# Another order of the blocks on every engine of a fused token, attention and int8 kernel

**Profile.** The page is one execution under the profiler, slowest core; times in us unless marked ns, Lnnn a source line. Parts: engine busy times, 40 slices in busy tenths (PEclk is TensorE's granted clock), DMA queues, the critical chain, the costliest instruction groups (busy, mean ns, idle before and its releaser), DMA issues.

```text
span 97.5 us, 2095 instructions
## 1 busy us (share of the span) xinstructions
PE 89.4 (92%) x682; PEld 82.5 (85%) x682; DVE 79.8 (82%) x217; ACT 75.5 (77%) x151; POOL 60.6 (62%) x105
## 2 busy tenths in 40 slices
PE   5999979999999999299999999999999799999960
PEld 5988789999859998299999999999999469879940
DVE  4282997799599999992989599999999999899680
ACT  1407966999898979984899999786689999898520
POOL 3000035985273747964279999981866896999930
PEclk9999999999999999999999999999999999999999
DMA  2999996599899999999979899982000033010374
GB/s 51 292 311 347 275 244 256 135 319 303 171 200 192 193 240 232 208 235 326 227 188 303 165 215 240 236 159 57 8 30 3 3 108 114 0 36 0 108 231 157
DMA packets 8137, 17.35 MB, mean 178 GB/s; under 512 B 855, under 2 KB 4799, under 8 KB 8127
## 3 DMA queue, kind: packets, MB, share of 16 engines
q0 software_dynamic: 2880, 10.49, 47.5%
q1 hardware_dynamic: 4815, 6.47, 21.4%
q10 hardware_dynamic: 432, 0.27, 1.3%
HBM read 14.81 MB, written 2.41 MB: 177 GB/s over the span
## 4 chain that ended last, share of the span: by engine, by line
PE 57%; DVE 19%; DMA 9%; issue 5%; POOL 4%; ACT 2%; POOLq 0%; DVEq 0%; ACTq 0%
DMA x_low<-x_dram 9%; PE h_ps L923 8%; PE h_ps L927 7%; PE h_ps L925 7%; PE h_ps L907 7%; DVE convT L798 5%; PE h_ps L1018 5%; DVE stats L717 4%; PE uvg_ps L989 3%; PE h_ps L1014 3%; PE acc_ps L1074 2%; PE xt_ps L973 2%; PE uvg_ps L1067 2%; PE xt_ps L1074 2%; DVE amax L828 2%
## 5 line engine op out<-in xcount | busy, mean ns | idle before, releaser
L923 PE MATMUL h_ps<-w_high,x_high 128*128 128x256 f32 x112 | 33.7, 301 | 2.4 <-DMA x_low<-x_dram 1.8
L927 PE MATMUL h_ps<-w_high,x_low 128*128 128x256 f32 x112 | 31.3, 279 | 0.0
L925 PE MATMUL h_ps<-w_low,x_high 128*128 128x256 f32 x112 | 31.3, 279 | 0.0
L409 POOL TENSOR_TENSOR rstd<-mv,exponent 128x2 f32<-128x2 f32 (+2 forms) x21 | 18.6, 916 | 16.0 <-DVE mv L720 16.0
L923 PEld LDWEIGHTS h_ps<-w_high,x_high 128*128 128x128 f32 x112 | 21.1, 188 | 3.3 <-ACT x_sb L653 2.1
L925 PEld LDWEIGHTS h_ps<-w_low,x_high 128*128 128x128 f32 x112 | 21.1, 188 | 0.2
L927 PEld LDWEIGHTS h_ps<-w_high,x_low 128*128 128x128 f32 x112 | 21.1, 188 | 0.0
L717 DVE BATCH_NORM_STATS2 stats<-h_ps 128x6 f32<-128x256 f32 (+1 forms) x36 | 13.8, 419 | 3.6 <-PE h_ps L1027 2.9
L798 DVE SCALAR_TENSOR_TENSOR convT<-xnT,conv_minus,convT 128x255 f32<-128x255 f32 (+1 forms) x24 | 13.3, 605 | 0.1
L445 POOL DMA_DIRECT2D x_low<-x_dram x10 | 9.1, 935 | 5.4 <-ACT x_low L541 5.4
L541 ACT ACTIVATE x_low<-x_high 128x1024 fp32r<-128x1024 f32 x10 | 10.6, 1062 | 0.7 <-DMA x_high<-x_dram 0.6
(11 more groups left out here) (121 smaller groups left out, 189.6 us busy)
## 6 DMA issues: line engine op xcount, KB each, us to landing
x_high<-x_dram POOLq DMA_DIRECT2D x10, 512.0 KB, 5.6
x_low<-x_dram POOLq DMA_DIRECT2D x10, 512.0 KB, 7.8
x_sb<-x_dram SPq DMA_DIRECT2D x4, 512.0 KB, 9.2
out_dram<-fin SPq DMA_DIRECT2D x8, 256.0 KB
x_sb<-x_dram SPq DMA_DIRECT2D x3, 256.0 KB, 4.2
par_sb<-par_dram SPq DMA_DIRECT2D x1, 325.0 KB, 8.8
txt_sb<-txt_dram SPq DMA_DIRECT2D x1, 308.0 KB
out_dram<-fin SPq DMA_DIRECT2D x4, 77.0 KB
```

The source lines that it names most:

```text
L409: nc.gpsimd.tensor_tensor(out_ap, var_ap, exponent[0:out_ap.shape[0], 0:out_ap.shape[1]], ALU.pow).then_inc(done, 1)
L923: nc.tensor.matmul(h_of(g)[:, t, :], x_high[:, g % RING, kc, at], w_high[:, kc, :], start=(kc == 0 and t == 0), stop=False, skip_group_che ...
L925: nc.tensor.matmul(h_of(g)[:, t, :], x_high[:, g % RING, kc, at], w_low[:, kc, :], start=False, stop=False, skip_group_check=True)
L927: last = nc.tensor.matmul(h_of(g)[:, t, :], x_low[:, g % RING, kc, at], w_high[:, kc, :], start=False, stop=(kc == KC - 1), skip_group_che ...
```

**Starting point.**

| quantity | value |
|---|---|
| median of 3 runs (97.6, 99.67, 99.58) | 99.58 us |
| profiled execution: its span | 97.5 us |
| TensorE busy | 89.4 us (92%) |
| VectorE, ScalarE, GpSimd busy | 79.8, 75.5, 60.6 us |
| moved by transfers | 17.35 MB, 178 GB/s |
| chain that ended last | TensorE 57%, VectorE 19%, transfers 9% |

**Task.**

```python
h = einsum('bhid,oi,od->bho', x, weighted_sum, weight)      # x: 4 x 512 x 256 x 4
h = concatenate([h, txt], axis=1)                            # 4 x 589 x 256
n = layernorm(h)
hid = relu(n @ gate_w1 + gate_b1); gate = sigmoid(hid @ gate_w2 + gate_b2)
glob = gate * (n @ U_w) * cumsum(n @ V_w, axis=1)
h = h + conv3(n, conv_w) + glob @ out_w + out_b
n = layernorm(h)
q_lhs, lhs_scale = round_to_int8(n, per row); q_rhs, rhs_scale = round_to_int8(rhs, per column)
h = h + (q_lhs @ q_rhs) * lhs_scale * rhs_scale
```

**Change tried.** Nearly every place in the tables is another one, on all engines, those of the rhs fold and of the text branch too. The helpers for rings and slots are written for any set of groups and give the same buffers as before. Three waits are added: the text's put and the token matmuls of groups 4 to 7 wait for the centred copy as well, and the warming matmuls wait for the last gates.

```diff
 GROUP_AT = dict(
-    stats=(2, 6, 13, 23, 31, 40, 50, 57),
+    stats=(0, 7, 13, 22, 30, 42, 51, 57),
-    rstd=(0, 4, 8, 15, 21, 32, 41, 44),
+    rstd=(0, 5, 9, 14, 22, 32, 44, 46),
-    norm=(4, 12, 21, 34, 46, 58, 71, 76),
+    norm=(2, 12, 21, 32, 49, 60, 72, 76),
-    turn=(209, 353, 433, 577, 705, 833, 1009, 1017),
+    turn=(113, 337, 449, 561, 721, 833, 1010, 1018),
-    move=(6, 15, 27, 36, 49, 61, 73, 79),
+    move=(4, 16, 26, 36, 52, 62, 74, 79),
-    hidden=(241, 371, 497, 625, 755, 865, 1014, 1020),
+    hidden=(305, 371, 497, 594, 753, 865, 1015, 1020),
...
-    chip_high0=(-1, 1, 5),
-    chip_high1=(-1, 2, 7),
-    chip_low0=(-1, 1, 5),
-    chip_low1=(-1, 3, 7),
-    cast=(-1, -1, -1, 1, 3, 7, 14, 20),
-    negate0=(-1, -1, -1, 11, 20, 26, 43, 50),
-    add0=(-1, -1, -1, 5, 9, 13, 23, 30),
-    negate1=(-1, -1, -1, 14, 23, 35, 45, 56),
-    add1=(-1, -1, -1, 6, 11, 18, 24, 35),
+    chip_high0=(-1, 1, 6),
+    chip_high1=(-1, 3, 7),
+    chip_low0=(-1, 2, 5),
+    chip_low1=(-1, 3, 6),
+    cast=(-1, -1, -1, 1, 3, 8, 13, 19),
+    negate0=(-1, -1, -1, 9, 15, 30, 45, 50),
+    add0=(-1, -1, -1, 4, 7, 15, 21, 27),
+    negate1=(-1, -1, -1, 11, 23, 31, 46, 56),
+    add1=(-1, -1, -1, 6, 11, 18, 24, 33),
 )
...
-TXT_AT = dict(turn=337, hidden=354, gates=369, stats=4, uv=12, norm=10, move=13, relu=16, sigmoid=18, rstd=2)
-RHS_AT = dict(turn=370, low=0, round=11, out=14, fold=22, fold_low=55, high=0, fold_high=63)
-DIAG_AT = 3
-WARM_AT = {1038: 7}
+TXT_AT = dict(turn=306, hidden=338, gates=369, stats=4, uv=12, norm=10, move=14, relu=17, sigmoid=19, rstd=2)
+RHS_AT = dict(turn=370, low=1, round=8, out=18, fold=20, fold_low=39, high=0, fold_high=41)
+DIAG_AT = 5
+WARM_AT = {1030: 7}
...
+                act.wait_ge(xc_ready, read)
...
+                    pe.wait_ge(xc_ready, read)
...
                     pe.wait_ge(xnT_ready, GROUPS)
+                    pe.wait_ge(gate_ready, B)
                     keep_warm(xt_ps[:, 0:P], WARM_AT[place])
```

More of the change, by code:

```diff
@@ new lines @@
+    rstd=(0, 5, 9, 14, 22, 32, 44, 46),
[3 more added lines that the diff above has]
+    hidden=(305, 371, 497, 594, 753, 865, 1015, 1020),
+    relu=(13, 20, 33, 39, 57, 66, 78, 81),
+    sums=(9, 15, 26, 28, 44, 50, 60, 64),
+    gates=(-1, 401, -1, 625, -1, 897, -1, 1021),
+    sigmoid=(-1, 22, -1, 44, -1, 67, -1, 84),
+    gated=(-1, 10, -1, 20, -1, 40, -1, 53),
+    high=(24, 25, 47, 48, 69, 70, 87, 88),
@@ L53 @@
+    low=(17, 21, 34, 35, 55, 56, 67, 69),
+    mid=(8, 18, 27, 38, 61, 63, 75, 85),
+    tap0=(10, 14, 25, 31, 46, 48),
+    tap2=(11, 16, 27, 32, 53, 54),
+    chip_high0=(-1, 1, 6),
[7 more added lines that the diff above has]
+    add1=(-1, -1, -1, 6, 11, 18, 24, 33),
 )
 ITEM_AT = dict(
-    put=(-1, -1, 33, -1, -1, 57, -1, -1, 82, -1, -1, 94),
@@ L57 @@
[L57 to L70, removed]
-)
-TXT_AT = dict(turn=337, hidden=354, gates=369, stats=4, uv=12, norm=10, move=13, relu=16, sigmoid=18, rstd=2)
@@ L74 @@
-RHS_AT = dict(turn=370, low=0, round=11, out=14, fold=22, fold_low=55, high=0, fold_high=63)
-DIAG_AT = 3
-WARM_AT = {1038: 7}
+    put=(-1, -1, 37, -1, -1, 59, -1, -1, 82, -1, -1, 93),
+    conv=(450, 498, 595, 705, 722, 834, 1012, 1016, 1022, 1025, 1028, 1033),
+    mix=(451, 499, 609, 706, 723, 835, 1013, 1017, 1026, 1027, 1032, 1035),
+    stats=(19, 23, 29, 37, 40, 47, 59, 61, 68, 70, 73, 77),
+    rstd=(12, 26, 28, 30, 34, 38, 48, 49, 57, 58, 67, 70),
+    centre=(28, 35, 43, 53, 55, 64, 77, 86, 90, 91, 95, 101),
@@ new lines @@
+    keep=(29, 34, 42, 51, 58, 65, 80, 92, 96, 97, 100, 104),
+    scale=(24, 33, 38, 41, 43, 49, 63, 66, 71, 74, 75, 79),
+    round=(16, 23, 29, 39, 43, 45, 51, 55, 60, 64, 65, 68),
+    lscale=(17, 31, 35, 37, 41, 42, 52, 59, 62, 63, 69, 71),
+    turn=(593, 737, 769, 945, 1009, 1014, 1024, 1031, 1036, 1037, 1039, 1042),
+    ints=(40, 54, 68, 71, 73, 83, 89, 94, 98, 99, 102, 103),
+    product=(626, 754, 929, 1011, 1019, 1023, 1029, 1034, 1038, 1040, 1041, 1043),
+    out=(36, 45, 52, 58, 62, 65, 72, 76, 78, 80, 81, 82),
@@ L78 @@
+    fin=(25, 36, 47, 50, 54, 56, 61, 66),
+)
+TXT_AT = dict(turn=306, hidden=338, gates=369, stats=4, uv=12, norm=10, move=14, relu=17, sigmoid=19, rstd=2)
+RHS_AT = dict(turn=370, low=1, round=8, out=18, fold=20, fold_low=39, high=0, fold_high=41)
+DIAG_AT = 5
+WARM_AT = {1030: 7}
 FIN_ON_DVE = 8
 ACC_TWO = 7
-PLAIN = 1
-BY_DMA = 3
+PLAIN = (0,)
+CHIP = (1, 2)
+FIRST_AFTER = 2
 RING = 3
@@ L269, in early_fusion_kernel @@
         LOADS = [(0, 1, 2, 4, 6, KC), (0, KC // 2, KC)] + [(0, KC // 2, KC)] * (GROUPS - 2)
-        x_loaded = [[sem(f"x_loaded{g}_{n}") for n in range(len(LOADS[g]) - 1)] for g in range(BY_DMA)]
+        WHOLE = sorted(PLAIN + CHIP)
+        SPLIT = [g for g in range(GROUPS) if g not in PLAIN]
+        BY_DMA = [g for g in SPLIT if g not in CHIP]
+        x_loaded = {g: [sem(f"x_loaded{g}_{n}") for n in range(len(LOADS[g]) - 1)] for g in WHOLE}
         ws_loaded = [sem(f"ws_loaded{c}") for c in range(CB)]
@@ L355, in early_fusion_kernel, with x_slot, ring, wait_ring @@
         fin_dve = sem("fin_dve")
+        def x_slot(g):
+            return WHOLE.index(g) % X_SLOTS
+        def ring(g):
+            return SPLIT.index(g) % RING
+        def wait_ring(eng, g):
+            if SPLIT.index(g) >= RING:
+                eng.wait_ge(tok_done, SPLIT[SPLIT.index(g) - RING] + 1)
         def load_x(eng, g, n):
             k = slice(LOADS[g][n], LOADS[g][n + 1])
+            if WHOLE.index(g) >= X_SLOTS:
+                eng.wait_ge(tok_done, WHOLE[WHOLE.index(g) - X_SLOTS] + 1)
             src = x[g - 1, :, k, :] if g else x0[k, :, :].rearrange("k p t -> p k t")
-            eng.dma_start(x_sb[:, g % X_SLOTS, k, :], src).then_inc(x_loaded[g][n], 16)
+            eng.dma_start(x_sb[:, x_slot(g), k, :], src).then_inc(x_loaded[g][n], 16)
         HALF_KC = [slice(0, KC // 2), slice(KC // 2, KC)]
         def turn_of(g):
-            return 16 * ((g - BY_DMA) // RING + 1)
+            return 16 * len([e for e in BY_DMA if e <= g and ring(e) == ring(g)])
         wt_ps = [ps[:, 0:D] for ps in (xt_ps, uvg_ps, qt_ps, h_ps[3])]
@@ L382, in _ @@
             sp.dma_start(rhs_sb[:, :, :], rhs).then_inc(rhs_loaded, 16)
+            for g in WHOLE[X_SLOTS:]:
+                load_x(sp, g, 0)
+                load_x(sp, g, 1)
             for j in range(ITEMS):
@@ L434, in load_high @@
             def load_high(g):
[L435 to L438, removed]
+                if g == BY_DMA[0]:
+                    pool.wait_ge(x_loaded[FIRST_AFTER][0], 16)
+                wait_ring(pool, g)
                 for n, k in enumerate(HALF_KC):
-                    nc.gpsimd.dma_start(x_high[:, g % RING, k, :], x[g - 1, :, k, :]).then_inc(high_loaded[g % RING][n],
+                    nc.gpsimd.dma_start(x_high[:, ring(g), k, :], x[g - 1, :, k, :]).then_inc(high_loaded[ring(g)][n],
                                                                                             16)
             def add_x(g, n):
-                pool.wait_ge(negated[n], g - BY_DMA + 1)
-                nc.gpsimd.dma_start(x_low[:, g % RING, HALF_KC[n], :], x[g - 1, :, HALF_KC[n], :],
-                                    accum_op=ALU.add).then_inc(low_ready[g % RING][n], 16)
+                pool.wait_ge(negated[n], BY_DMA.index(g) + 1)
+                nc.gpsimd.dma_start(x_low[:, ring(g), HALF_KC[n], :], x[g - 1, :, HALF_KC[n], :],
+                                    accum_op=ALU.add).then_inc(low_ready[ring(g)][n], 16)
             for place in range(PLACES):
@@ L527, in chip_high @@
                 act.wait_ge(x_loaded[g][n], 16)
-                if g - RING >= PLAIN:
-                    act.wait_ge(tok_done, g - RING + 1)
-                nc.scalar.activation(x_high[:, g % RING, HALF_KC[n], :], x_sb[:, g % X_SLOTS, HALF_KC[n], :],
+                wait_ring(act, g)
+                nc.scalar.activation(x_high[:, ring(g), HALF_KC[n], :], x_sb[:, x_slot(g), HALF_KC[n], :],
                                      ACT.Copy).then_inc(chip_high_ready[n], 1)
@@ L537, in negate @@
             def negate(g, n):
[L538 to L541, removed]
+                act.wait_ge(high_loaded[ring(g)][n], turn_of(g))
+                wait_ring(act, g)
+                nc.scalar.activation(x_low[:, ring(g), HALF_KC[n], :], x_high[:, ring(g), HALF_KC[n], :], ACT.Copy,
                                      scale=-1.0).then_inc(negated[n], 1)
@@ L576, in put_txt @@
                 j = ITEMS_PER_B * b + HALVES
-                act.wait_ge(h2_ready, j if b < B - 2 else j - 1 if b < B - 1 else LAST - 1)
+                read = j if b < B - 2 else j - 1 if b < B - 1 else LAST - 1
+                act.wait_ge(h2_ready, read)
+                act.wait_ge(xc_ready, read)
                 nc.scalar.activation(h_item(j)[0:T, 0, :], txt_sb[:, b, :], ACT.Copy).then_inc(txt_put, 1)
@@ L586, in conv_mid @@
                 act.wait_ge(xnT_ready, g + 1)
+                if g == 0:
```

(36 more changed lines are left out.)

**After the run.** The edit cost 11.2% of the run time.

The changed kernel takes 109.04 us (median of 4 runs, 108.53 to 110.55), the kernel before 98.92 us (4 runs, 97.6 to 99.67): 10.1 us more. The ratio is 1.112, with a 95% interval of 1.103 to 1.122; it is a little above 109.04 / 98.92 = 1.102, since it is taken without those runs of either kernel that fell in a slower state of the chip. The profiled execution has a span of 107.5 us, 10.0 us over that of before.

A forecast was written before the change was run, and what follows sets the result against it. The prediction took TensorE, fed through a ring of transfers, to bound the kernel. 3.8 us lost at the start, less 1.0 absorbed and 0.4 for better places later, gave +2.4 on 99.58: 102.0 us, between 99.0 and 104.4.

The forecast's parts named there:

- the lower clock behind the gap: TensorE's granted clock after its idle time ahead of group 1: the prediction had no term for it.
- the many places behind the start: Better places later in the order, the rhs fold leaving VectorE's busiest stretch: a gain of 0.4 us.
- The gap: TensorE ahead of group 1: it starts 4.2 us later, group 0's turn fills 0.44 us, 3.8 us net lost.
- What would come back: TensorE's 1.8 us wait for a low part absorbs at most part of the loss: 1 us regained.
- The added waits on copies: Waits for copies added by the change: should be met already, with no term in the sum.

**Why the prediction was wrong.**

The prediction was slower, 102.0 us with 99.0 to 104.4; measured were 109.04 us, slower but far outside the range. Two of its steps failed: the lower clock behind the gap was put at nothing, and the many places behind the start were put at a small gain where they cost 3.6 us.

**The cause of the outcome.** More than half of the 10.1 us is the start: TensorE turns (transposes) group 0 right behind its matmuls, and so waits idle through the whole normalisation of that group, and then works at the lower clock. With the start alone put back the changed kernel took 103.69 us (5.35 less); with the start alone changed the old kernel took 105.46 us (6.5 more). The rest lies behind the last group of tokens: with the last part of the order alone put back the kernel took 106.07 us (3.0 less). With both put back it took 100.87 us, about 1.9 us over the old one.

**The gap.** The forecast was that group 1 would start 4.2 us late, at 16.9 us, because VectorE would make the statistics first and the weight splits and low half behind them, and that the turn of group 0 would fill 0.44 us of the gap, so that 3.8 us net are lost. VectorE's low half was in fact done at 16.71 us, as forecast. But the turn filled nothing: its input, the normalised copy, came at 16.69 us, just as late (GpSimd's reciprocal root took 1.52 us of that, about as long as before, where TensorE was at work on group 1 meanwhile), and the turn stood in front of group 1. From 12.68 us, where group 1 started before, to the turn at 16.74 us are 4.1 us, against 3.8: this term was nearly right. Either block alone would have held group 1 back; no run put back only one of them.

**The clock.** This step failed: it was missing from the sum. The granted clock was at full, 2.4 GHz, in the kernel before. After 4.46 us without a matmul its mean was 0.68 in the stretch to the end of group 1, and the first matmuls there started 0.21 us apart, as at 1.2 GHz, instead of 0.12; group 1 started at 17.85 us. With the gap filled by idle matmuls the clock stayed at 1.00, the turn and group 1 took 6.32 instead of 8.86 us, and the kernel took 106.68 us: 2.4 us of the start's loss are the clock. The Trainium skill, "TensorE: Matmul & The Clock Gate", section "What's actually happening", says that "the default state is throttled, and activity releases the throttle"; the trace agrees, with 0.21 us from matmul to matmul behind the idle gap and 0.12 us where there was none.

**What would come back.** Of the loss 1 us was to be absorbed by TensorE's wait for group 4's low part. That the transfers start late with TensorE was right: they stood empty from 21.5 to 26.9 us. With the start alone changed that wait fell by 0.7 us, from 1.8 to 1.1, but of the 6.5 us lost at group 1's end 6.2 were still lost at group 7's. With the whole change the wait fell to 0.2 us, and 6.6 us became 6.0. So 0.3 to 0.6 us came back instead of 1.

**The places later on.** This step failed: a gain of 0.4 us was written for all the blocks behind the start, on the word of one moved block, the rhs fold. From the old kernel with only its start changed (105.46 us) to the whole change (109.04 us) they cost 3.6 us, and nearly all of it lies behind group 7, where 29.0 us remain instead of 24.9; the last part put back alone gave 3.0 us. In that part GpSimd got the rounding of an item ahead of the reciprocal root of group 6, and at that time the rounding took 2.88 us, where the one before it took 0.93 us and the same rounding took 0.99 us with the last part put back; TensorE waited 1.5 us for the outcome and 1.8 us for later roundings. This is read from the traces; which blocks of the last part make up its 3 us was not taken apart. That the place of seven warming matmuls was to blame fell: putting it back alone gave 108.68 us, 0.4 us less and within the spread. The middle cost nothing behind the late start (52.9 us between the ends of groups 1 and 7, against 53.2 with only the start changed) and 1.9 us behind the old one (55.4 against 53.5); why is open. The added waits on copies, forecast as met already, showed 0.4 us ahead of one group.

**Sum.** The forecast 3.8 - 1.0 - 0.4 = +2.4 us, laid on a median of 99.58 that is 98.92 with a fourth run, stands against 6.5 for the start (by the trace 4.1 gap and 2.5 clock, of which some tenths came back) and 3.6 for all the rest, which is 10.1 us. Counted the other way round, from the changed kernel back to the old, it is 5.35 for the start, 3.0 for the last part and about 1.9 for the middle: the parts are not independent.

**What to carry to other kernels.**

When work is reordered on an engine that is busy 92% of the time, look first at what fills each of its waits: a block whose input needs a round trip over three other engines should have other work ahead of it. An idle gap is to be priced with the clock behind it: here 4.46 us of idling cost another 2.4 us. In a table of many places, do not price the moves that were not followed at zero or as a small gain; here they cost 3.6 us. And a part's price holds for the order around it: the middle cost 1.9 us behind one start and nothing behind the other.

**What the runs showed that was not expected.**

GpSimd's rounding of one item takes 0.93 us for its two instructions at 71.34 us, where VectorE runs a reduction, a reciprocal and the start of a running sum beside it. It takes 2.88 us at 75.07 us, where VectorE runs the convolution's taps and then a subtraction at the same time. The timeline of the kernel after, VectorE beside the slow rounding, then GpSimd's quick one:

```profile
75.17 1.82 DVE L820 SCALAR_TENSOR_TENSOR convT<-xnT,conv_minus,convT 128x255 f32<-128x255 f32 x4
77.02 1.28 DVE L842 TENSOR_TENSOR glob<-glob 32x256 fp32r<-32x256 f32 x2
```

```profile
71.34 0.93 POOL L503 TENSOR_SCALAR v<-xc,qmul 128x256 int16<-128x256 f32 x2
```

With the last part put back the taps ran from 77.08 to 78.90 us, and the text item's addition on GpSimd beside them took 2.26 us instead of the 0.72 us it took in the kernel after, where VectorE was idle. The Trainium skill, "SBUF — State Buffer", section "Who interferes with whom", says that a VectorE instruction with two inputs in SBUF contends with a GpSimd instruction that reads SBUF; the taps and GpSimd's rounding are such a pair, and the trace agrees with its 2.88 against 0.93 us. The reciprocal root of group 0 fits too: it took 1.51 us beside VectorE's weight splits, two-input subtractions, and 0.70 us at 79.66 us with VectorE idle. No run here separated the two engines by anything but their order.
